# Eight mixed layers on eight cores: norms joined to the work behind them, window attention and its MLP in one program, clips on ScalarE

## The chip, the cores and the metric

The kernel runs on the 8 cores of one Trainium2 chip. Every core computes the whole network for two sequences of 256 tokens with 128 features; the cores exchange nothing. The metric is the device time of one execution in microseconds (us), which is that of the slowest core. Each core has TensorE (PE; its weight loads are shown as PEld), VectorE (DVE), ScalarE (ACT), GpSimd (POOL) and SyncE (SP), which here only issues transfers.

## The reference

Eight stages follow each other; each adds its result to the running array `x`, and all but the mixtures read a layer norm of it:

```
x = x + L0_attn_a(_layernorm(x))   # rms norms; softmax attention and a selective scan; silu MLP
x = x + L0_ffn(_layernorm(x))      # two layers: attention in a band of 64 tokens, GELU MLP
x = x + L0_attn_b(_layernorm(x))   # norms its input again; causal attention
x = x + L0_ffn(_layernorm(x))
x = x + L1_attn_a(_layernorm(x))   # causal attention, rotary
x = x + L1_ffn(_layernorm(x))      # mixture of 8 experts, the best 2; layer norm of the sum
x = x + L1_attn_b(_layernorm(x))   # attention by random features
x = x + L1_ffn(_layernorm(x))
```

The selective scan carries, for each of 128 features, 128 states over the tokens:

```
dA = jnp.exp(dt[:, :, None] * A)
h = dA * h + dt[:, :, None] * bt[:, None, :] * xt[:, :, None]
y = jnp.sum(h * ct[:, None, :], axis=-1)
```

A layer of `L0_ffn` takes a unit vector of each head's 64 queries and keys, `t / clip(norm(t), 1e-12)`, turns them by position, lets every token attend its own and the earlier 64 tokens, and adds the product with `wo`; then a norm and `a * gelu(g)` with 341 hidden features.

## The kernel before

Arrays lie with features on the 128 partitions and the 512 tokens of a core (two tiles of 256, one to a sequence) along the row. The kernel is a list of programs. Each is one block in which every engine has its own list of instructions, written by hand, in the order in which they run; engines of a program meet through semaphores that are waited for by count. At a program's end all engines meet at a barrier, so no instruction of the next starts before the last of this one is done. There are 65 programs. No planner orders anything: what stands in an engine's list is its order, and SP's list is the order in which transfers are issued.

Programs that this text speaks of:

- `norm_stage` (L183): centre (PE, L191), square (ACT, L213), mean (PE, L199), Ln and Exp (ACT, L219, L222) and scale (DVE, L236 to L249). It has 18 instances.
- `Weights.get` (L2923): a program in which SP waits for one group of weights and no engine does anything else; `start_late` (L2910) is one in which SP issues later groups.
- `l0_attn_a`: two norms (layer norm, then rms), projections (L312), `stack_stage` (L487), `attention_stage` (L637), `output_stage` (L918), gates of the scan (L2257), its time steps `delta` (L2324), the scan (L2488), output (L918), a norm and the silu MLP (`gated_mlp_stage`, L967).
- The scan works on 16 groups of 16 features and one sequence, two groups a trip. A unit holds 4 states of all groups' rows: PE spreads decays (L2503) and inputs (L2521) over the partitions, ACT takes the exponential (L2607) and copies (L2613), POOL or DVE multiplies by B (L2703, L2672), DVE scans 1024 columns (L2686). PE reads out with C (L2537, L2552). SP fetches decays, inputs, B and C of each group from scratch in memory, the first two groups at the program's start.
- The window program (L1333): PE projects, ACT and DVE form squares, the clip (DVE, L1561), Ln and Exp (L1487, L1489); DVE and POOL turn the vectors (L1567 to L1581 and L1655 to L1666), then 8 rounds of scores, softmax and values follow, `mix` (L1438) and adds (L1601, L1605). A norm program and the GELU MLP (L967) come behind each.
- `keep_busy` (L127, its products on L131): products of 256 columns whose result nobody reads, put where PE would idle.

## Time and profile before

| | |
|---|---|
| median of 3 runs | 987.43 us (982.99 to 994.24) |
| the profiled execution's own time | 988.16 us |
| its span on the slowest core, core 1 | 986.4 us |
| spans of the 8 cores | 973.2 to 986.4 us |
| busy share of core 1's span: PE, DVE, ACT, POOL | 81%, 57%, 51%, 30% |

The profile's page shows core 1. A row of a stretch gives its bounds and length, then how long PE, PEld, DVE, ACT and POOL were busy in it (and with how many instructions), the granted TensorE clock as a share of full speed, the mean busy share of the transfer engines and GB/s. Stretches in the rows below run from one program's end barrier to the next one's, unless the prediction says otherwise.

### The profile page before, as it was taken

To read this page: it belongs to the slowest core of one execution; us is meant where nothing else is said; L and a number is where in the kernel's file an instruction comes from. 1 tells how busy PE (TensorE), PEld (TensorE's weight loads), DVE (VectorE), ACT (ScalarE), POOL (GpSimd) and SP (SyncE) were. 2 spreads that over 40 slices of the span, in tenths; PEclk is the share of its full clock that TensorE was granted. 3 is DMA by queue.
4 is the path that set the end of the run, shared out by engine and by line. 5 is a ranking of instruction groups with operands and counts; after the bars stand their busy time and mean duration, and the time that the engine had idled before them with its cause. 6 is when DMAs were issued, how large, how long until landed. Compare 5 with 4: busy or idle time off the path is not lost. (4 is left out here: it accounts for less than half of the span.)

```text
span 986.4 us, 16716 instructions; the slowest of 8 cores (973.2 to 986.4 us)
## 1 busy us (share of the span) xinstructions
PE 801.1 (81%) x6377; PEld 548.8 (56%) x6377; DVE 561.7 (57%) x885; ACT 507.5 (51%) x940; POOL 294.9 (30%) x217
## 2 busy tenths in 40 slices
PE   4878178877878897898899889889788899777998
PEld 2544045555556465466654646646564587533876
DVE  1772499999944964963342593595364244254244
ACT  3444377877834663664435454555444482233830
POOL 0485088887820550460010271064011000000000
PEclk7989558898889999999888888999999999998999
DMA  9400211101011300300000210020040030000110
GB/s 282 158 2 1 74 45 25 26 29 33 18 46 59 86 2 1 86 2 1 1 1 2 51 36 1 17 70 1 23 154 1 1 87 1 1 1 0 48 40 11
DMA packets 20239, 37.53 MB, mean 38 GB/s; under 512 B 3904, under 2 KB 15808, under 8 KB 19392
## 3 DMA queue, kind: packets, MB, share of 16 engines
q1 hardware_dynamic: 20160, 36.46, 13.1%
q8 instruction: 51, 0.84, 0.3%
q14 instruction: 28, 0.23, 0.1%
HBM read 25.37 MB, written 1.61 MB: 27 GB/s over the span
## 5 line engine op out<-in xcount | busy, mean ns | idle before, releaser
L2703 POOL TENSOR_TENSOR arena<-arena 128x1024 f32<-128x1024 f32 x56 | 130.7, 2355 | 60.4 <-ACT arena L2613 60.4
L2686 DVE TENSOR_TENSOR_SCAN arena<-banks,arena 128x1024 f32<-128x1024 f32 x64 | 142.2, 2272 | 9.0 <-ACT banks L2607 7.2
L1655 POOL TENSOR_TENSOR arena<-arena 128x512 f32<-128x512 f32 x32 | 50.2, 1567 | 110.9 <-DMA arena<-arena 110.9
L2607 ACT ACTIVATE banks<-banks 128x1020 f32<-128x1020 f32 x64 | 64.5, 1008 | 30.9 <-PE banks L2503 30.0
L2503 PE MATMUL banks<-arena 128*128 128x255 bf16 x256 | 48.4, 323 | 30.8 <-DVE arena L2686 29.5
L452 DVE TENSOR_REDUCE arena<-banks 128x4 f32<-128x1024 f32 (+1 forms) x48 | 49.8, 1045 | 36.4 <-PE banks L439 30.7
L1158 ACT ACTIVATE arena<-banks,arena 128x256 f32<-128x256 f32 x128 | 55.8, 473 | 22.5 <-PE banks L1117 22.5
L131 PE MATMUL banks<-w_constants_bf 128*128 128x256 bf16 x429 | 61.8, 293 | 5.9 <-PEq L2923 3.3
L2613 ACT COPY arena<-banks 128x512 f32<-128x512 f32 x112 | 60.6, 598 | 11.6 <-PE banks L2521 11.5
L213 ACT ACTIVATE arena<-banks 128x256 f32<-128x256 f32 x30 | 11.5, 383 | 106.6 <-PE banks L191 105.5
L2521 PE MATMUL banks<-arena,w_ssm_scan 96*128 96x256 bf16 x256 | 48.3, 322 | 18.0 <-ACTq L2183 13.4
L1127 PE MATMUL banks<-arena 128*128 128x256 f32 x256 | 59.6, 389 | 0.0
L131 PEld LDWEIGHTS banks<-w_constants_bf 128*128 128x128 bf16 x429 | 44.4, 105 | 23.8 <-issue 13.7
L1117 PE MATMUL banks<-Z,arena 128*128 128x256 f32 x256 | 57.4, 380 | 0.0
L776 ACT ACTIVATE arena<-banks 128x1024 f32<-128x1024 f32 (+1 forms) x48 | 40.7, 880 | 31.5 <-PE banks L688 21.4
L1214 DVE TENSOR_TENSOR arena<-arena 128x256 f32<-128x256 f32 x128 | 43.3, 415 | 23.4 <-ACT arena L1158 11.9
L1127 PEld LDWEIGHTS banks<-arena 128*128 128x128 f32 x256 | 49.5, 195 | 8.2 <-issue 1.3
L2503 PEld LDWEIGHTS banks<-arena 128*128 128x128 bf16 x256 | 23.0, 110 | 53.2 <-DVE arena L2686 45.9
L1117 PEld LDWEIGHTS banks<-Z,arena 128*128 128x128 f32 x256 | 48.5, 190 | 6.9 <-issue 0.4
L1666 POOL TENSOR_TENSOR arena<-arena,w_constants 128x512 bf16<-128x512 f32 x32 | 37.0, 1156 | 31.3 <-DVE arena L1581 31.3
L2521 PEld LDWEIGHTS banks<-arena,w_ssm_scan 96*128 96x128 bf16 x256 | 29.3, 115 | 26.6 <-DVE banks L2657 14.1
L1581 DVE TENSOR_TENSOR arena<-arena 128x512 f32<-128x512 f32 x32 | 35.9, 1121 | 8.6 <-POOL arena L1661 8.0
(315 smaller groups left out, 1680.7 us busy)
## 6 DMA issues: line engine op xcount, KB each, us to landing
arena<-arena SPq DMA_DIRECT2D x48, 128.0 KB, 2.3
arena<-in_l_ffn SPq DMA_DIRECT2D x1, 4197.0 KB, 17.5
arena<-scratch_g SPq DMA_DIRECT2D x16, 256.0 KB, 7.3
w_l_ffn<-in_l_ffn SPq DMA_DIRECT2D x1, 3863.5 KB, 31.8
arena<-in_term_picks SPq DMA_DIRECT2D x2, 1536.0 KB, 12.6
arena<-arena SPq DMA_DIRECT2D x32, 64.0 KB, 2.0
w_l_attn_a<-in_l_attn_a SPq DMA_DIRECT2D x1, 1573.5 KB, 12.0
w_ssm_scan<-in_ssm_scan SPq DMA_DIRECT2D x1, 1545.5 KB, 21.3
```

Source lines behind the costliest of these rows:

```text
L131: pe.matmul(k.psum[:, bank, 0:256], k.cb["ident"], k.cb_first, start=True, stop=True)
L452: return dve.tensor_reduce(to, banks[:, :, :, 0:look_keys(n, causal)], AX_X, ALU.max)
L1117: pe.matmul(hbank[f], w1[:, e, f * 128:(f + 1) * 128], z[:, cols(i, u)], start=True, stop=True)\
L1127: last = pe.matmul(obank[u], w2[:, e, f, :], hid[u, e][:, f, :], start=False, stop=(e == EXPERTS - 1 and f == 3))
L1158: act.activation(hid[u, e][:, f, :], hbank[f], ACT.Relu, bias=b1[:, e, f:f + 1])\
L1655: pool.tensor_tensor(half[b][:, g, :], half[b][:, g, :], sin_w, ALU.mult).then_inc(sides[b].sem, 1)
L2503: last = pe.matmul(decay_bank[n % 2][:, i // 2, i % 2 * SEQ + 1:i % 2 * SEQ + SEQ], selected[dg][:, d * 128:d * 128 + 128], DS[par][:, d / ...
L2521: last = pe.matmul(ring(t, n, half)[:, i * SEQ:i * SEQ + SEQ], pick[0:96, d * 128:d * 128 + 128], US[par][0:96, :], start=True, stop=True)
L2607: act.activation(bank, bank, ACT.Exp).then_inc(decayed.sem, 1)
L2613: act.copy(buffer_of(t, n)[:, half * 512:half * 512 + 512], ring(t, n, half)).then_inc(copied.sem, 1)
L2686: dve.tensor_tensor_scan(own(n), line(decay_bank[n % 2]), own(n), 0.0, ALU.mult, ALU.add)\
L2703: pool.tensor_tensor(four(h[par][:, m * 1024:m * 1024 + 1024]), four(buffer_of(t, n)), Bs[par].unsqueeze(1).to_broadcast([128, 4, SEQ]), A ...
```

## The change

- `norm_stage` gives way to a class `Norm` whose instructions are put into the program that uses the norm. Users wait for each tile by itself (`norm.wait`).
- Two norms in a row become one with a constant that stands for both (`eps5_5`, `eps5_6`), in `attn_b` and at the start of `l0_attn_a`.
- Waits for weights go to the ends of other programs' SP lists (`take`); the programs of L2923 and L2910 go.
- In `l0_attn_a` the gates stand ahead of attention, the time steps are computed in the projection's program, scratch is sent from there, and in the stack program SP waits for it and issues the first two groups' fetches (`fetch_ahead`). POOL clears the readers there.
- The attention's output product moves into the scan's first trip. `spin` puts fillers ahead of the scan's input products. At the scan's end, POOL and DVE multiply the last 8 of 32 features' states by C and PE adds them up.
- Both window layers, their MLPs and the norms of one `l0_ffn` form one program. The clip becomes a Relu on ACT. The second layer's position factors are computed by DVE ahead of the first MLP.
- `keep_busy` uses constants that are there earlier, and stands in more places (gates, windows, random features, outputs).
- The carried bias (L899) and the preparation of the random features' program (L1831) join the programs behind them.

```diff
 def keep_busy(k, pe, bank, n):
-    if "constants_bf16" in k.weights.known:
-        for _ in range(n):
-            pe.matmul(k.psum[:, bank, 0:256], k.cb["ident"], k.cb_first, start=True, stop=True)
+    means = k.c["mean"].bitcast(BF16)
+    for _ in range(n):
+        pe.matmul(k.psum[:, bank, 0:256], means[:, 0:128], means, start=True, stop=True)
...
+class Norm:
+    def pe(self, pe, idle):
+        if self.center:
+            for t in range(TILES):
+                self.center_product(pe, t)
+        keep_busy(self.k, pe, idle, 3)
+        for t in range(TILES):
+            self.mean_product(pe, t)
+        keep_busy(self.k, pe, idle, 6)
...
             @block.sync
             def _(sp):
+                beside.deltas.wait_sent(sp)
+                beside.loads.fetch_ahead(sp)
...
+        pe.wait_ge(squares[0].sem, squares[0].at("clip0"))
+        keep_busy(k, pe, 2, 8)
+        maxima(0)
...
+        mix(0)
+        values(rounds[-1])
+        pe.wait_ge(added.sem, added.at("shifted0"))
+        mlp.norm.center_product(pe, 0)
+        keep_busy(k, pe, 2, 8)
+        mix(1)
+        mlp.norm.mean_product(pe, 0)
+        keep_busy(k, pe, 2, 4)
+        pe.wait_ge(added.sem, added.at("shifted1"))
+        mlp.norm.center_product(pe, 1)
+        keep_busy(k, pe, 2, 4)
+        mlp.norm.mean_product(pe, 1)
+        mlp.pe(pe, added)
...
-            def clip(b, g):
-                dve.wait_ge(projected[b].sem, projected[b].at(f"ss{g}"))
-                dve.tensor_scalar(sq[b][:, g, :], own_bank[b][g], TINY, None, ALU.max).then_inc(rotated[b].sem, 1)
+        def clip(b, g):
+            act.wait_ge(projected[b].sem, projected[b].at(f"ss{g}"))
+            act.activation(sq[b][:, g, :], own_bank[b][g], ACT.Relu, bias=k.c64["minus_tiny"]).then_inc(squares[b].sem, 1)
...
-            pe.wait_ge(ready.sem, ready.at(4))
...
-            def inputs(t, n):
+            def spin(to, n):
+                for _ in range(n):
+                    pe.matmul(to, k.c["mean"].bitcast(BF16)[:, 0:128], k.c["mean"].bitcast(BF16), start=True, stop=True)
+            def inputs(t, n, idle=0):
...
+                    spin(ring(t, n, half)[:, 0:SEQ], idle)
...
+                        inputs(t, n + 2, idle=0 if 2 <= m < 6 else (1 if m == 7 else 3))
+                    if first and n == 1:
+                        outputs()
...
-            read_last(24, 32)
             turn(trips, 0, trips - 1)
+            pe.wait_ge(weighted_pool.sem, weighted_pool.at(1))
+            for d in range(24, 28):
+                add_up(d)
...
-        norm_stage(k, f"n{n}a", k.X, [(k.Z, None, None)], True, "eps5")
-        norm_stage(k, f"n{n}b", k.Z, [(k.H, w["g"], None)], True, "eps5")
-        softmax_attention(k, f"attn{n}", k.H, w["wq"], w["wk"], w["wv"], True, k.Z)
+        softmax_attention(k, f"attn{n}", k.H, w["wq"], w["wk"], w["wv"], True, k.Z,
+                          norm=(k.X, [(k.H, w["g"], None)], True, "eps5_5"))
```

Three places show how instructions move. The first is DVE's list at the head of a window layer, where the sequence 0's vectors are formed; before:

```order
L1557 COPY arena<-banks 128x512 x2
L1561 TENSOR_SCALAR arena<-banks 128x512 x2
L1567 TENSOR_TENSOR arena<-arena 128x512
L1577 TENSOR_TENSOR arena<-arena 128x512
L1581 TENSOR_TENSOR arena<-arena 128x512
L1557 COPY arena<-banks 128x512
```

and in the change ACT's list there, L1717 being the clip, L1722 and L1725 Ln and Exp:

```order
L1708 COPY arena<-banks 128x512
L1709 ACTIVATE arena<-banks 128x512
L1712 ACTIVATE arena<-arena 128x512
L1717 ACTIVATE arena<-banks,w_l_ffn 128x512 x2
L1722 ACTIVATE arena<-arena,w_l_ffn 128x512
L1725 ACTIVATE arena<-arena,w_l_ffn 128x512
```

The clips leave DVE's list, where they stood between the copies and the turning, and stand in ACT's between squares and Ln.

The second is DVE at the end of a layer's attention: L1601 and L1605 are its adds, L238 and L247 the norm's scale, L1553 the next layer's position factors; before:

```order
L1601 TENSOR_TENSOR H<-banks,Y 64x256
L1601 TENSOR_TENSOR H<-banks,Y 64x255
L1605 TENSOR_TENSOR Y<-banks,Y 128x256
L1333 UNCONDITIONAL_BRANCH
L225 UNCONDITIONAL_BRANCH
L238 SCALAR_TENSOR_TENSOR arena<-banks,w_l_ffn,arena 128x256
L247 TENSOR_SCALAR Z<-arena,w_l_ffn 128x256
```

and in the change, where L1843 and L1849 are the adds, L335 and L342 the scale, L1949 the factors and L1452 the MLP's product:

```order
L1843 TENSOR_TENSOR H<-banks,Y 64x256
L1843 TENSOR_TENSOR H<-banks,Y 64x255
L335 SCALAR_TENSOR_TENSOR arena<-banks,w_l_ffn,arena 128x256
L342 TENSOR_SCALAR Z<-arena,w_l_ffn 128x256
L1849 TENSOR_TENSOR Y<-banks,Y 128x256
L335 SCALAR_TENSOR_TENSOR arena<-banks,w_l_ffn,arena 128x256
L342 TENSOR_SCALAR Z<-arena,w_l_ffn 128x256
L1949 TENSOR_SCALAR arena<-w_l_ffn 128x256 x4
L1452 SCALAR_TENSOR_TENSOR arena<-banks,w_l_ffn,arena 128x256 x2
```

The branches, which are program ends, are gone, and tile 0's scale stands ahead of tile 1's last add.

The third is SP around the scan's start, in the change (L591 ends the stack program, L3269 opens the scan's; before, these fetches stood behind the branch that opens the scan):

```order
L696 UNCONDITIONAL_BRANCH
L2515 DMA arena<-scratch_u 32x256 x3
L2521 DMA arena<-scratch_d 16x2x256 x8
L2527 DMA arena<-scratch_b 128x256
L2531 DMA arena<-scratch_c 128x256
L2515 DMA arena<-scratch_u 32x256 x3
L2521 DMA arena<-scratch_d 16x2x256 x8
L2527 DMA arena<-scratch_b 128x256
L2531 DMA arena<-scratch_c 128x256
L591 UNCONDITIONAL_BRANCH
L3269 UNCONDITIONAL_BRANCH
L3275 DMA arena<-Z 128x256 x2
```

Attention's program lies between them now, and SP has no instruction in it.

## Rows read from the trace of the kernel before

**Rows 1.** All cores: span, mean granted clock.

```profile
core 1: 986.4 us, clock 0.900
core 3: 973.2 us, clock 0.940
core 7: 985.7 us, clock 0.917
```

**Rows 2.** Stretches of core 1: bounds and length, busy time of each engine, clock, transfers.

```profile
7.14:19.23 12.09, 5.58 (x12) 3.37 (x12) 2.58 (x6) 6.15 (x13) 0.00 (x0) 0.78 1.01 319
19.60:32.68 13.08, 9.49 (x32) 6.54 (x32) 6.22 (x14) 5.57 (x14) 2.56 (x4) 0.82 1.03 351
88.43:91.50 3.07, 2.62 (x14) 2.02 (x14) 0.85 (x2) 0.00 (x0) 0.00 (x0) 1.00 0.00 0
100.21:113.71 13.50, 2.49 (x8) 1.14 (x8) 7.01 (x20) 6.65 (x15) 0.00 (x0) 0.59 0.30 97
312.52:312.91 0.39, 0.00 (x0) 0.00 (x0) 0.00 (x0) 0.00 (x0) 0.00 (x0) 1.00 0.00 0
```

**Rows 3.** The scan and the output behind it, core 1, same columns.

```profile
125.52:282.41 156.89, 125.33 (x1593) 85.94 (x1595) 149.91 (x78) 124.12 (x195) 129.51 (x56) 0.83 0.11 27
282.41:289.93 7.52, 4.58 (x210) 3.76 (x201) 0.00 (x1) 0.74 (x2) 0.00 (x0) 0.81 0.01 2
289.93:294.87 4.94, 3.33 (x10) 2.08 (x10) 0.85 (x2) 0.00 (x0) 0.00 (x0) 0.50 0.59 174
```

**Rows 4.** DVE in time at the scan's start: start, length, operation [idle before, releaser].

```profile
122.15 1.29 DVE L2672 TENSOR_TENSOR arena<-banks,arena 128x512 f32<-128x512 f32 x2 [5.53 <-DMA arena<-scratch_b]
125.52 2.29 DVE L2686 TENSOR_TENSOR_SCAN arena<-banks,arena 128x1024 f32<-128x1024 f32 x1 [2.07 <-ACT banks L2607]
```

**Rows 5.** The scans as a group: busy, mean ns, idle before by releaser.

```profile
L2686 DVE TENSOR_TENSOR_SCAN arena<-banks,arena 128x1024 f32<-128x1024 f32 x64 | 142.2, 2272 | 9.0 <-ACT banks L2607 7.2 <-POOL arena L2703 1.2
```

**Rows 6.** A window program, its head, then norm and MLP behind it, stretches of core 1.

```profile
318.64:378.02 59.38, 49.08 (x376) 32.01 (x376) 42.68 (x68) 33.55 (x64) 27.19 (x20) 1.00 0.15 37
320.79:343.87 23.08, 18.27 (x86) 10.33 (x86) 21.46 (x30) 14.36 (x26) 11.18 (x9) 1.00 0.39 92
378.02:394.26 16.24, 13.95 (x65) 10.79 (x65) 7.36 (x16) 7.87 (x14) 0.00 (x0) 0.89 0.00 1
```

**Rows 7.** The clips and ACT's Ln in that program, as groups.

```profile
L1561 DVE TENSOR_SCALAR arena<-banks 128x512 f32<-128x512 f32 x8 | 5.2, 680 | 0.3 <-PE banks L1347 0.3
L1487 ACT ACTIVATE arena<-arena 128x512 f32<-128x512 f32 x8 | 5.0, 622 | 1.3 <-DVE arena L1561 1.3
```

**Rows 8.** All engines in time from that program's last add to the next layer.

```profile
377.20 0.42 DVE L1605 TENSOR_TENSOR Y<-banks,Y 128x256 f32<-128x256 f32 x1
...
382.84 1.28 ACT L115 ACT_TABLE_LOAD   x1
...
385.13 0.47 ACT L1000 ACTIVATE arena<-banks,w_l_ffn 128x256 f32<-128x256 f32 x1 [1.00 <-PE banks L976]
...
389.44 0.47 ACT L1000 ACTIVATE arena<-banks,w_l_ffn 85x256 f32<-85x256 f32 x1 [0.39 <-PE banks L976]
...
394.40 3.69 PE L1339 MATMUL banks<-H,w_l_ffn 128*128 128x256 f32 x16 [1.31 <-PEq L967]
```

**Rows 9.** Two programs ahead of the random features: norm, preparation; stretches of core 1.

```profile
851.58:856.14 4.56, 3.60 (x23) 2.76 (x23) 0.85 (x2) 2.44 (x6) 0.00 (x0) 1.00 0.01 4
856.14:858.01 1.87, 0.45 (x2) 0.29 (x2) 1.24 (x6) 0.00 (x0) 0.00 (x0) 1.00 0.00 0
```

**Rows 10.** A low clock: core 1, then core 3; last a window program inside it, core 1.

```profile
465.50:626.00 160.50, 144.00 (x1065) 90.53 (x1064) 77.36 (x133) 74.93 (x140) 31.36 (x39) 0.81 0.06 14
465.50:626.00 160.50, 136.20 (x1125) 91.19 (x1124) 86.59 (x154) 80.79 (x152) 31.16 (x39) 0.99 0.06 14
554.02:618.24 64.22, 58.22 (x376) 36.73 (x376) 42.16 (x68) 33.44 (x64) 27.14 (x20) 0.81 0.14 34
```

**Rows 11.** The fillers as a group over the whole execution, from the page.

```profile
L131 PE MATMUL banks<-w_constants_bf 128*128 128x256 bf16 x429 | 61.8, 293 | 5.9 <-PEq L2923 3.3
```

More of the change, by code:

```diff
@@ L921, in _ @@
             pe_s.prime(pe)
+            for n, (w, b) in enumerate(carried):
+                last = pe.matmul(k.psum[:, 2, 0:1], w, b, start=(n == 0), stop=(n == len(carried) - 1))
+            if carried:
+                last.then_inc(carry.sem, 1)
             for i in range(TILES // 2):
@@ L929, in _ @@
             keep_busy(k, pe, 7, 6)
+        @block.sync
+        def _(sp):
+            k.weights.start_late(sp, late)
+            if carried:
+                k.weights.take(sp, *AFTER_WINDOWS)
         @block.vector
@@ new lines, in sync @@
+    def sync(sp):
+        for b in seqs:
+            for own in together[b]:
+                for g in own:
+                    if g % 2:
+                        sp.wait_ge(rotated[b].sem, rotated[b].at(f"cp{g}"))
+                    else:
+                        sp.wait_ge(squares[b].sem, squares[b].at(f"cp{g}"))
+                which = slice(own[0], own[-1] + 1)
+                for n in range(4):
+                    sp.dma_start(half[b][rows(n), which, :], raw[b][rows(n ^ 1), which, :])\
+                        .then_inc(swapped[b][own[0]].sem, 16)
@@ new lines, in factors, with window_layers_stage @@
+    def factors(dve):
+        for m, (scale, partner) in enumerate(((w["qs"], w["qp"]), (w["ks"], w["kp"]))):
+            cols = slice(m * SEQ, (m + 1) * SEQ)
+            for to, of, by in ((cos_w, "cos", scale), (sin_w, "sin", partner)):
+                dve.tensor_scalar(to[:, cols], tables[of][:, cols], by, None, ALU.mult).then_inc(cleared.sem, 1)
+    return tensor, scalar, vector, gpsimd, sync, factors, mlp
+def window_layers_stage(k, first, second):
+    one = window_layer(k, **first)
+    two = window_layer(k, earlier=one[6], **second)
+    with k.nc.Block() as block:
@@ L1528, in _ @@
[L1528 to L1544 removed]
+            one[1](act)
@@ L1682, in _ @@
-            low(1, 3)
+            one[3](pool)
+            two[3](pool)
         @block.sync
         def _(sp):
-            for b in seqs:
-                for own in together[b]:
-                    for g in own:
-                        if g % 2:
-                            sp.wait_ge(rotated[b].sem, rotated[b].at(f"cp{g}"))
-                        else:
-                            sp.wait_ge(squares[b].sem, squares[b].at(f"cp{g}"))
-                    which = slice(own[0], own[-1] + 1)
-                    for n in range(4):
-                        sp.dma_start(half[b][rows(n), which, :], raw[b][rows(n ^ 1), which, :])\
-                            .then_inc(swapped[b][own[0]].sem, 16)
+            one[4](sp)
@@ L2260, in _ @@
             pe_s.prime(pe)
+            norm.pe(pe, 7)
+            k.weights.wait(pe, "l0_attn_a")
             for i in range(TILES):
+                norm.wait(pe, i)
                 x = xn[:, tok(i, TILE)]
@@ L2275, in _ @@
             act_s.prime(act)
+            norm.act(act)
             k.load_table(act, SIGMOID_SET)
+            k.weights.wait(act, "l0_attn_a")
+            act.wait_ge(ready.sem, ready.at(1))
             for i in range(TILES):
@@ new lines, in _ @@
+            act.activation(variance, variance, ACT.Ln, bias=k.c["eps5"]).then_inc(root.sem, 1)
+            act.wait_ge(root.sem, root.at("ln"))
+            act.activation(variance, variance, ACT.Exp, scale=-0.5).then_inc(root.sem, 1)
+            deltas.take_ranks(act)
+            squares(0)
+            deltas.sizes(act)
+            roots(0, "q")
+            deltas.exponential(act, 0)
+            roots(0, "k")
+            deltas.logarithm(act, 0)
+            deltas.exponential(act, 1)
@@ L2433, in _, with scan_stage @@
-            for n in range(2):
-                sp.wait_ge(sent[n].sem, sent[n].at(96 * (TILES // 2)))
-                sp.wait_ge(whole[n].sem, whole[n].at(16))
-    k.arena.used = at
-def scan_stage(k, name, xh, w, cst, selected, out, big):
+            deltas.send(sp, B, C)
+            k.weights.take(sp, "term_picks", "constants_bf16")
+def scan_stage(k, name, xh, w, cst, selected, loads, project, put_in, out, big):
     nc = k.nc
```

1424 lines of the change are left out of this document (907 added, 517 removed).

## The prediction

> **What bounds the kernel now.** I read the table of cores first: core 1 ends last, at 986.4 us, core 7 only 0.7 us before it, core 3 13 us earlier [rows 1]. The profiled execution took 988.16 us, 1.8 more than its span and 0.7 more than the median, so the sum below is taken from 988.2 and 0.7 of it is given back at the end. Then I cut core 1's span at the programs' ends and read each stretch by itself, since no engine bounds the whole. Three kinds of time show. In the scan DVE is the bound: 64 scans of 2272 ns are 145 us [rows 5], and DVE is busy 149.91 of the 156.89 us from the first scan on, with 7 us of gaps [rows 3]. In the window programs PE is busy 49.08 of 59.38 us, but their head belongs to DVE, 21.46 of 23.08 us [rows 6]. Between these lie small programs in which one chain of dependent instructions runs and nothing fills the rest: two norms and a weight wait at the start take 12.09 us with no engine over 6.15 [rows 2], a norm 4.56 [rows 9], an empty wait 0.39 [rows 2]. The change works on all three kinds, mostly the last.
>
> **The change part by part**, as savings on core 1.
>
> *Front of the first stage: 12.* The projection (13.08) and the time steps (13.50) become one program [rows 2]. In the second PE is busy 2.49 us and its clock is 0.59; DVE and ACT, 7.01 and 6.65, carry it. Together DVE has 13.2 us and ACT 12.2 of work, the chain of the projection leaves gaps, so I take 20.2 for both: 6.4 saved (bounds: 0 if they run end to end, 13 if all is hidden). The attention's output program goes, 3.07; its two adds, 0.85 of DVE in the same row, land in the scan where DVE is the bound, so 2.2. Three empty waits go, 1.1. The two norms at the start become one inside the gates: the rms half is some 4.8 us of the 12.09, but transfers run at a share of 1.01 all through that stretch, and the weights set the time at which the gates can start. I take 1.9 with the wait at the start. Preparation of the gates: 0.3.
>
> *The scan: 13.7.* Before, its program opens at 113.71, where that of the time steps ends [rows 2], DVE's first feed waits 5.53 us for B from scratch, and the first scan stands at 125.52 [rows 4]: 11.81 us of lead. With the first two groups fetched during the stack program, a whole attention program earlier, the lead is the start of a program, an input product and what lies between feed and scan, 3.37 [rows 4]: 4.1. So 7.7 are saved. Cover: SP has nothing else in the stack program, and waits there for the scratch to land; if that were late, the stack's end would be, and the price is paid back there. Then the gaps: 7.2 us of DVE's 9.0 idle before scans is ACT's exponential coming late, and ACT's waits on PE [rows 5]; 2.07 of it is the first scan's. PE's clock is 0.83 on average in the scan [rows 3]. The new fillers are to hold it up: I take 6 saved (bounds 0 and 7); what is late next is POOL's product, 1.2 us so far [rows 5]. The tail after the last scan, 7.52 us [rows 3], has 64 small products fewer but three multiplications and a clear more; I take 0, between 1.5 gained and 1.5 lost.
>
> *Output and MLP of the first stage: 3.9.* Issue of late weights and output product take 4.94 us at a clock of 0.50 [rows 3]. Without the program for the issue and with the product at full clock (the same kind of program took 3.07 for four products where this one has two [rows 2]), 1.9. The norm ahead of the MLP loses a barrier and the wait of one tile for the other, 2.0.
>
> *Window layers: 42.6 in two stages.* (a) Eight clips of 680 ns leave DVE [rows 7], where DVE is busy 93% of the head [rows 6]: up to 5.4 us. They cost ACT eight times some 0.63, the length of its other 512-column passes [rows 7]; ACT is busy 14.36 of those 23.08 us [rows 6], so it has room, but the clip now stands in the same queue as squares, Ln and Exp. I take half, 2.8 a layer (bounds 0.5 and 4). (b) From layer one to layer two: the norm and MLP took 16.24 [rows 6], from the last add at 377.62 to the next layer's first product at 394.40, 16.8 [rows 8]. In the change tile 0's centre stands ahead of the second sequence's mix, so its norm is over when the mix is. Tile 1's chain (centre, square, mean, Ln, Exp: about 2.3 us) ends at 380, the table load of 1.28 [rows 8] at 381.2, where the first GELU stood at 385.13: 3.9. The six GELUs, 0.86 apart before (4.31 for five) [rows 8], were paced by PE; now PE is ahead and ACT and DVE pace them at about 0.55: 1.6. The next layer begins after tile 0 and without a barrier: 1.7. Sum 7.2. (c) At the stage's end the same without the last item but with the other barrier: 7.0. (d) The first norm joined: 1.3, and a wait of 0.39 once. So 5.6 + 7.2 + 7.0 + 1.3 = 21.1, 21.5 the first time.
>
> *The second attention: 6.5.* One of two norms, 4.56 at full clock [rows 9], two empty waits of 0.39, and a barrier with the wait of one tile for the other, 1.2. *The third: 3.4*: issue, wait, bias and a barrier. *Mixtures: 1.5* for a joined norm in each. *Random features: 4.9*: the preparation, 1.87, a wait, 0.4, and 2.7 for its joined norm and the fillers, an estimate from the 2.0 of the MLP's norm above.
>
> Sum: 12 + 13.7 + 3.9 + 42.6 + 6.5 + 3.4 + 1.5 + 4.9 = 88.5. 988.2 − 88.5 − 0.7 = **899 us**, with 885 to 915 as this case's own range.
>
> **A rule that speaks against the change.** Core 1 ran at 0.81 from 465.5 to 626 us where core 3 had 0.99 [rows 10]; a window program took 64.22 us in it, against 59.38 outside [rows 6, 10], 8% more. Ahead of it core 1 had run a window program at 1.00 and a norm with its MLP at 0.89 [rows 6], and core 3 had run the same programs. I leave the stretch as it is in the sum. By that rule more fillers and fewer gaps would bring more such time; that is the second rival.
>
> **Rivals.**
> 1. *The 0.81 stretch doesn't come back on the core that ends last.* It is in core 1's own time, 160.5 us at 8% more, some 12 us. Core 7, with a mean clock of 0.917 against core 1's 0.900 [rows 1], would then end last, and I take for it what I take for core 1. 899 − 11 = 888. 12%.
> 2. *The limit reaches further.* After the scan 696 − 63 = 634 us are left, of which 160 run at 0.81 already: 474 × 8% = 38, so 937. For it: denser products everywhere. Against: core 3, with the same products, has a mean clock of 0.940 [rows 1]. 10%.
> 3. *The window stages give only their barriers.* ACT, with clips, squares, Ln and Exp in one queue, releases DVE no earlier, and GELU waits as before. Then 42.6 shrinks to some 8: 934. For it: Ln waited for the clip for only 1.3 us in all [rows 7]. 10%.
> 4. *The scan's fillers take PE's slack.* Some 160 of them at 293 ns [rows 11] are 47 us, where PE idles 31.6 of 156.89 [rows 3]: 15 lost and the 6 not won, 920. For it: the low clock doubles what a filler takes. Against: at the full clock the other products shrink too. 6%.
> 5. *Slower.* PE falls to the half level in the window layers and stays there: the 49.08 busy us at 1.00 [rows 6] become 98, so a layer takes 41 us more than forecast. 88 us are eaten at 2.2 layers; with three of four, 1022. For it: the level is 0.50 where PE mostly idles [rows 3]. Against: even the head, with PE busy 18.27 of 23.08, held 1.00 [rows 6]. 2%.
>
> **How the numbers follow.** The forecast has 60%, the rivals 12, 10, 10, 6 and 2. The range from 876 to 936 holds the forecast with its bounds and rivals 1, 3 and 4, and leaves out most of rival 2 and all of 5. The runs before spread over 1.1%, so about 1% is what tells a change from none. Faster by over 1% are all cases but rival 5: 0.96; within 1%, where several rivals fall together, 0.02; slower 0.02.
>
> **What would show it.** In the trace after: the first scan about 4 us after its program opens, and no idle on the DMA; gaps between scans under 1 us in sum and a clock near 1.00 in the scan; the first GELU 3 to 4 us after the last add of the second sequence, where it was 7.5; a program of both window layers at about 137 us with its joined norms (twice 56.6, 9.6 and 9.4 for the MLPs, 4.4); no stretch where no engine is busy. Wrong it would be if the window head is still 23 us long, or if cores show 0.81 over most of the second half.

## The result: 904.4 us against 986.4, ratio 0.916

| | before | changed |
|---|---|---|
| median | 986.39 us (982.99 to 994.24, 4 runs) | 904.38 us (904.25 to 981.11, 4 runs) |
| ratio, 95% interval | | 0.9158, [0.909, 0.9226] |
| the profiled execution's own time, its span | 988.16, 986.4 (core 1) | 904.48, 902.4 (core 2) |

In two of the changed kernel's five recorded executions, 981.11 and 935.43 us, all of cores 4 to 7 had lower mean granted clocks (0.81 to 0.93), and the ratio and the profile are taken from the others. The forecast was 899 us, 876 to 936.

The cores of the changed kernel: span and mean granted clock.

```profile
core 1: 902.2 us, clock 0.966
core 2: 902.4 us, clock 0.962
core 3: 896.6 us, clock 0.971
core 7: 896.8 us, clock 0.973
```

All cores now lie between 896.6 and 902.4 us; before, 973.2 to 986.4 [rows 1]. Cores 0 and 1 had the 0.81 stretch [rows 10], cores 2 to 7 had none, and in this profile no core has one. The half level became rarer on all of them too: by the clock records of the two profiles a core spent 118 to 166 us at 0.50 before and spends 49 to 70 us there now, so a part of what the stretches below save is time at a higher clock. I compare core 1 for the time, and the mean of cores 2 to 7 for what the edits did by themselves. Savings in us, cut at the same points of the program:

| stretch | forecast | core 1 | mean of cores 2 to 7 |
|---|---|---|---|
| start to the scan's end (front 12, scan 13.7) | 25.7 | 20.3 | 24.3 |
| output and MLP of the first stage | 3.9 | 5.2 | 5.1 |
| window layers, two stages | 42.6 | 38.7 | 34.6 |
| second attention | 6.5 | 14.5 | 6.5 |
| third attention | 3.4 | 3.2 | 3.8 |
| mixtures | 1.5 | −0.9 | 0.0 |
| random features | 4.9 | 3.2 | 5.5 |
| sum | 88.5 | 84.2 | 79.8 |

The edits gave 80 where 88.5 were forecast, and 8 of the missing 8.7 lie in the window layers. Core 1 also lost its 0.81 stretch: 8.0 in the second attention and 5.4 in the second window stage, 13 in all beside the other cores. The two errors have opposite signs; that 899 came so close is luck to that extent.

### The profile page after: what moved, and what is told of

The parts are those of the page before. It is cut to its first block and busy times, and to the rows that moved or that the text cites. A ratio compares the mean times of both kernels' runs of the same rounds, so it can differ in the third digit from the quotient of the medians.

```text
span 902.4 us, 16439 instructions; the slowest of 8 cores (896.6 to 902.4 us)
## 1 busy us (share of the span) xinstructions
PE 781.1 (87%) x6457; PEld 548.1 (61%) x6457; DVE 538.5 (60%) x852; ACT 521.6 (58%) x962; POOL 301.2 (33%) x223
## 5 line engine op out<-in xcount | busy, mean ns | idle before, releaser
L131 PE MATMUL banks<-w_constants_norm 128*128 128x256 bf16 x473 | 65.6, 280 | 9.3 <-PEq L2791 5.9
L131 PEld LDWEIGHTS banks<-w_constants_norm 128*128 128x128 bf16 x473 | 46.8, 101 | 27.2 <-issue 15.3
L3004 PE MATMUL banks<-arena 128*128 128x255 bf16 x256 | 41.3, 287 | 20.6 <-DVE arena L3233 17.7
L886 ACT ACTIVATE arena<-banks 128x1024 f32<-128x1024 f32 (+1 forms) x48 | 40.2, 879 | 28.5 <-PE banks L798 19.8
L3028 PE MATMUL banks<-arena,w_ssm_scan 96*128 96x256 bf16 x256 | 45.9, 284 | 2.4 <-ACTq L2482 1.5
L3004 PEld LDWEIGHTS banks<-arena 128*128 128x128 bf16 x256 | 21.1, 101 | 38.8 <-DVE arena L3233 35.5
L1830 DVE TENSOR_REDUCE arena<-banks 128x2 f32<-128x256 f32 x64 | 28.4, 485 | 21.3 <-PE banks L1584 21.3
L1809 DVE TENSOR_TENSOR arena<-arena 128x512 f32<-128x512 f32 x32 | 37.0, 1178 | 5.2 <-ACT arena L1717 3.8
L607 PE MATMUL banks<-arena 128*128 128x256 bf16 x288 | 34.5, 273 | 3.3 <-DVE arena L665 3.3
```

The costliest lines, as they stand in the source:

```text
L131: pe.matmul(k.psum[:, bank, 0:256], means[:, 0:128], means, start=True, stop=True)
L3004: last = pe.matmul(decay_bank[n % 2][:, i // 2, i % 2 * SEQ + 1:i % 2 * SEQ + SEQ], selected[dg][:, d * 128:d * 128 + 128], DS[par][:, d / ...
L3028: last = pe.matmul(ring(t, n, half)[:, i * SEQ:i * SEQ + SEQ], pick[0:96, d * 128:d * 128 + 128], US[par][0:96, :], start=True, stop=True)
```

## The profile after

Stretches of core 1, columns as before: gates with their norm; projection and time steps; the scan; output; norm and MLP; the first stage of window layers in one program.

```profile
7.69:27.33 19.64, 14.88 (x57) 10.82 (x57) 6.08 (x17) 7.99 (x14) 0.00 (x0) 0.83 1.01 328
27.33:50.15 22.82, 12.42 (x40) 7.84 (x40) 13.14 (x34) 12.48 (x31) 4.06 (x5) 0.76 0.57 193
105.43:269.66 164.23, 137.35 (x1864) 101.61 (x1864) 152.18 (x87) 126.66 (x200) 133.31 (x60) 0.97 0.10 24
269.66:271.86 2.20, 1.76 (x10) 1.26 (x10) 0.85 (x2) 0.00 (x0) 0.00 (x0) 1.00 0.17 34
271.86:287.02 15.16, 13.76 (x67) 11.00 (x67) 5.89 (x14) 7.92 (x16) 0.00 (x0) 1.00 0.54 162
287.03:427.48 140.45, 129.62 (x917) 88.23 (x917) 90.36 (x154) 95.04 (x178) 54.58 (x41) 0.99 0.13 31
```

Projection and time steps took 26.58 in two programs [rows 2] and take 22.82 in one: 3.8 saved of the 6.4 forecast; DVE's 13.14 and ACT's 12.48 are the work that was counted, so the chain leaves more gaps than I took. The gates' program shows why the start gave little. DVE, then PE, core 1, in time:

```profile
15.28 0.48 DVE L335 SCALAR_TENSOR_TENSOR S<-banks,w_l_attn_a,arena 128x256 f32<-128x256 f32 x1 [14.38 <-DMA w_l_attn_a<-in_l_attn_a]
...
16.26 1.19 PE L2611 MATMUL banks<-S,w_l_attn_a 128*128 128x256 f32 x2 [3.31 <-issue]
```

The joined norm's last step, the scale by weights (L335), waits for them until 15.28, as its two predecessors did with a wait of their own [rows 2]; PE stands still for 3.3 us. Transfers still run at a share of 1.01, so here the edit took instructions out of a stretch that the transfers set.

The scan. DVE's first feed and first scan in time, then the 64 scans as a group:

```profile
106.85 1.29 DVE L3213 TENSOR_TENSOR arena<-banks,arena 128x512 f32<-128x512 f32 x2 [0.91 <-PE banks L3028]
110.19 2.29 DVE L3233 TENSOR_TENSOR_SCAN arena<-banks,arena 128x1024 f32<-128x1024 f32 x1 [2.06 <-ACT banks L3144]
```

```profile
L3233 DVE TENSOR_TENSOR_SCAN arena<-banks,arena 128x1024 f32<-128x1024 f32 x64 | 140.8, 2265 | 3.3 <-ACT banks L3144 3.2
```

The feed no longer waits for a transfer, where it had 5.53 us of that [rows 4]; the first scan stands 4.76 us after the program's start (110.19 − 105.43), 11.81 before, and 4.1 in the forecast. Idle time before scans fell from 9.0 to 3.3 us [rows 5], and the clock in the program is 0.97. Both terms are there: 7.05 and 5.7 against 7.7 and 6. The tail lost about 1.5 us, the bad end of its range.

A window layer's head, a stretch of the same length from the first copy as in rows 6, and four rows in time that end with the values' projection:

```profile
293.30:316.36 23.06, 19.02 (x92) 10.96 (x92) 17.45 (x23) 19.04 (x34) 12.64 (x10) 1.00 0.39 92
```

```profile
297.00 0.69 DVE L1809 TENSOR_TENSOR arena<-arena 128x512 f32<-128x512 f32 x1 [1.28 <-ACT arena L1717]
...
311.21 0.72 ACT L1725 ACTIVATE arena<-arena,w_l_ffn 128x512 f32<-128x512 f32 x1
...
311.84 1.41 ACT L1717 ACTIVATE arena<-banks,w_l_ffn 128x512 f32<-128x512 f32 x2
...
313.30 1.55 PE L1563 MATMUL banks<-w_l_ffn,H 128*128 128x512 f32 x3 [0.78 <-ACT arena L1717]
```

DVE went from 21.46 us busy to 17.45, ACT from 14.36 to 19.04, and the head is as long as it was: PE's L1563 stands 20.0 us after the first copy (293.30), its predecessor L1357 stood 19.8 after it, behind DVE's clip:

```profile
340.63 1.98 PE L1357 MATMUL banks<-w_l_ffn,H 128*128 128x512 f32 x4 [1.07 <-DVE arena L1561]
```

Between 295 and 313.3 ACT has one pass behind the other; the last two clips come behind the Ln and Exp of other groups, and PE waits for them as it waited for DVE's clips. The bound moved from one engine to the other.

From the last add of the second sequence to the next layer, in time: last add, table load, first and last GELUs, next layer's first product.

```profile
349.64 0.42 DVE L1849 TENSOR_TENSOR Y<-banks,Y 128x256 f32<-128x256 f32 x1
...
351.22 1.28 ACT L115 ACT_TABLE_LOAD   x1
352.52 0.84 ACT L1437 ACTIVATE arena<-banks,w_l_ffn 128x256 f32<-128x256 f32 x2
...
354.82 0.95 ACT L1437 ACTIVATE arena<-banks,w_l_ffn 128x256 f32<-128x256 f32 x2 [0.28 <-DVE arena L1452]
...
358.78 1.46 PE L1545 MATMUL banks<-H,w_l_ffn 128*128 128x256 f32 x6
```

From that add's end (350.06) to the first GELU 2.5 us pass, where it was 7.5; the six GELUs take 3.25 us from the first's start to the last's end, 4.78 before; the next layer begins 8.7 us after the add where it was 16.8 [rows 8]. (The add itself stands later now, since tile 0's scale goes ahead of it.)

The mixture. PE in time, then the 3.4 us behind it, core 1:

```profile
748.08 0.67 PE L1242 MATMUL banks<-Y,arena 8*128 8x256 f32 x2 [1.95 <-DVE arena L1332]
748.67 5.62 PE L1244 MATMUL banks<-arena 128*128 128x256 f32 x17
```

```profile
749.40:752.80 3.40, 3.40 (x9) 2.69 (x8) 3.40 (x11) 0.00 (x0) 0.00 (x0) 0.50 0.00 0
```

After 1.95 us of idle PE (the same idle time stood there before the change) the clock falls to half for 3.4 us. On most cores this happened only in the second mixture before; now it happens in both, on all eight.

## The experiments

The runs are from several chips, on which the kernel before took 986.4 to 1009.7 us in the median. Where a microsecond or two is at stake, the rows of a stretch decide, not the whole time.

**One part undone at a time, from the changed kernel.** The clips back on DVE, in their old places:

```diff
-            act.activation(sq[b][:, g, :], own_bank[b][g], ACT.Relu, bias=k.c64["minus_tiny"]).then_inc(squares[b].sem, 1)
+            dve.tensor_scalar(sq[b][:, g, :], own_bank[b][g], TINY, None, ALU.max).then_inc(rotated[b].sem, 1)
```

> The changed kernel with the eight clips of each window layer back on DVE, in the order of the kernel before; all else as changed. Theory A (the clip's move is worth little, since the product for the values waits for the last clip of sequence 1 at the same moment in both, 20 us after the layer's first copy): from the first copy to the first mix 48.8 us again instead of 47.5 in the first layer of a stage and 48.5 in the second, 2 to 4 us in all, so 906 to 908 us. Theory B (the prediction's term, 2.8 a layer): 11 us more, 915. Theory C (ACT is now the bound and DVE the better place): same or faster than 904.

907.54 us (906.75 to 907.69), 3.2 above the changed kernel. Its two window stages, core 1:

```profile
284.41:428.11 143.70, 129.71 (x917) 88.54 (x917) 99.27 (x170) 86.37 (x162) 53.93 (x41) 0.99 0.13 30
491.85:633.92 142.07, 128.14 (x917) 87.51 (x917) 99.70 (x170) 86.30 (x162) 54.06 (x41) 1.00 0.13 31
```

9 us of DVE come back per stage and the stage is 3.2 and 0.7 longer than with the clips on ACT (140.45, 141.42): a clip term of 0.3 to 1.6 a layer instead of 2.8. Theory A.

The scan without its fillers:

```diff
             def spin(to, n):
-                for _ in range(n):
-                    pe.matmul(to, k.c["mean"].bitcast(BF16)[:, 0:128], k.c["mean"].bitcast(BF16), start=True, stop=True)
+                return
```

> The changed kernel without the fillers ahead of the scan's input products (152 products of 256 columns); all else as changed. Theory A (they hold PE's clock up and so the exponentials come in time): mean clock of the scan's program back from 0.95 to 0.97 towards 0.81 to 0.83, idle of DVE before scans from 3.3 back to 8 or 9 us, time 909 to 911. Theory B (the gaps went because the loads and the start are out of the way): idle stays near 3 us, time 904. Theory C (they take PE's slack): 2 us or more faster.

910.87 us (908.91 to 913.9). The scan's program and its scans, core 1:

```profile
103.57:273.83 170.26, 134.56 (x1712) 93.38 (x1712) 153.46 (x87) 126.99 (x200) 133.39 (x60) 0.86 0.09 23
```

```profile
L3232 DVE TENSOR_TENSOR_SCAN arena<-banks,arena 128x1024 f32<-128x1024 f32 x64 | 142.2, 2273 | 7.9 <-ACT banks L3143 5.1 <-POOL arena L3257 2.4
```

Theory A: without them the clock is 0.86, the scans wait 4.6 us more, and the program is 6.0 longer. 152 fillers (1864 − 1712 products) cost less than they bring.

The first two groups' fetches at the scan's start again:

```diff
                 beside.deltas.wait_sent(sp)
-                beside.loads.fetch_ahead(sp)
...
+            loads.fetch_ahead(sp)
             straight(0)
```

> The changed kernel with the first two groups' fetches (26 transfers) at the start of the scan's list on SP instead of in the stack program; all else as changed. Theory A (the lead of the scan was these transfers): first scan 11 to 12 us after the program opens instead of 4.8, the stack program at most 1 us shorter, time 910 to 912. Theory B (the lead was the wait of all engines for the clears): first scan within 6 us, time 904 to 906.

909.89 us (909.48 to 910.08). DVE's first feed:

```profile
110.47 1.29 DVE L3212 TENSOR_TENSOR arena<-banks,arena 128x512 f32<-128x512 f32 x2 [6.85 <-DMA arena<-scratch_b]
```

The wait for B is back, the first scan stands 10.7 us behind the program's start (103.12), and the program takes 170.19: 6.0 of the 7.05 that the lead had gained. Theory A.

The two window layers in two programs, all else in place:

```diff
-            one[0](pe)
-            two[0](pe)
...
+            one[0](pe)
...
+    with k.nc.Block() as block:
+            two[0](pe)
```

> The changed kernel with each stage of two window layers cut into two programs, a barrier between the first layer with its MLP and the second; all else as changed. Theory A (what fusing gives is that the second layer starts on tile 0 and without a barrier): first GELU to next layer's first product 7.7 to 8.3 us instead of 6.3, two stages, 3 to 4 us in all, 907 to 908. Theory B (a barrier alone, some 0.4): 905. Theory C (the gain of 17 us a stage hangs on it): 915 or more.

904.68 us (903.74 to 904.79); 73.06 and 67.90 in place of 140.45. The time is theory B's, but the mark that theory A named is there. First GELU and the next layer's first product, core 1:

```profile
351.05 0.84 ACT L1437 ACTIVATE arena<-banks,w_l_ffn 128x256 f32<-128x256 f32 x2
...
358.78 3.48 PE L1545 MATMUL banks<-H,w_l_ffn 128*128 128x256 f32 x15 [1.31 <-PEq L1958]
```

They lie 7.73 us apart, on every core, where the changed kernel has 6.26: fusing the two layers is worth 1.5 us a stage. On core 1 the stage is only 0.5 longer, since its second layer, which in the changed kernel holds 3.4 us at half clock, stays at 1.00 here and takes 47.47 instead of 48.47 us from first copy to first mix.

Tile 0's centre behind the second mix instead of ahead of it:

```diff
-        pe.wait_ge(added.sem, added.at("shifted0"))
-        mlp.norm.center_product(pe, 0)
         keep_busy(k, pe, 2, 8)
         mix(1)
+        pe.wait_ge(added.sem, added.at("shifted0"))
+        mlp.norm.center_product(pe, 0)
         mlp.norm.mean_product(pe, 0)
```

> The changed kernel with tile 0's centre product behind the second sequence's mix instead of ahead of it, in all four window layers; everything else in its place, the fillers too. Theory A (the order of the tiles is a part of what the transition gained): the mean of tile 0 and the centre of tile 1 now stand behind one another on PE after the mix, and ACT's Ln and Exp of tile 0 stand ahead of tile 1's square, so the first GELU comes 0.7 to 1.5 us later than the 11.71 us after the mix of the first sequence that the changed kernel shows; four layers give 3 to 6 us: 907 to 910, a window program 142 to 143.5. Theory B (the first GELU waits for the table load behind tile 1 alone, and only the lost barrier and the wait for all tiles made the gain): under 1.5 us in all, 904 to 906, the first GELU at 11.7 to 12.0.

902.79, 904.78 and 904.97 us in three of seven executions; in the other four, 911.54 to 951.72 us, cores 4 to 7 had lower mean clocks than the rest, and the profile, of the one of 911.54, shows stretches at 0.81 there (more on those below). The first GELU stands 12.53 us after the mix of the first sequence instead of 11.71, in all four layers: 0.8 each, as A had it. But the time is B's: the stages took 142.13 and 141.70 on core 1, and 141.03 and 140.99 on core 3, so 1.8 to 2.0 of the 3.3 arrive there, and none is seen in the time. The rest was given back ahead of it: in the second stage the clock stays at 1.00 on core 3, where the changed kernel has two drops to half and 0.98. So the order of the tiles is 0.8 us of each transition; no run takes away by itself the rest of it, a norm that starts without a barrier ahead of it and without the wait for both tiles.

**What the fillers are worth.** No filler anywhere in the changed kernel (`keep_busy` and `spin`, and eight more of the same kind in the scan):

```diff
-    means = k.c["mean"].bitcast(BF16)
-    for _ in range(n):
-        pe.matmul(k.psum[:, bank, 0:256], means[:, 0:128], means, start=True, stop=True)
+    return
```

> The changed kernel without any filler (neither those of the scan nor those of all other programs). Theory A (fillers pay all over): the scan as without its own, 170 us, and 5 to 15 us more in norms, windows and random features by stretches at half clock, 915 to 925 us. Theory B (they only pay in the scan): 910 to 912. On stretches at 0.81: if the fillers keep these away, mean clocks of single cores fall under 0.91 in some runs and window programs of both layers reach 148 us; if not, no core shows one.

932.91 us (932.9 to 933.1), ratio to before 0.9246 [0.9228, 0.9264]: 28.5 us slower than with fillers, more than either theory had. Scan, output of the second attention, the time of the random features and the first window stage, core 1:

```profile
105.09:275.44 170.35, 134.34 (x1704) 93.20 (x1704) 153.49 (x87) 126.80 (x200) 133.44 (x60) 0.85 0.08 23
498.52:503.20 4.68, 3.75 (x8) 2.52 (x8) 0.85 (x2) 0.00 (x0) 0.00 (x0) 0.50 0.00 0
792.55:847.95 55.40, 40.82 (x230) 21.73 (x230) 24.30 (x40) 18.52 (x34) 0.00 (x0) 0.81 0.00 1
294.92:434.75 139.83, 124.49 (x848) 81.70 (x848) 91.37 (x154) 94.93 (x178) 55.40 (x41) 0.98 0.13 31
```

The loss is wherever small programs meet (the output runs wholly at half clock, 4.68 where the same kind of program took 3.07 at full clock [rows 2]) and in the scan; the first window stage, dense by itself, loses nothing and is even 0.6 shorter. The mean clocks of the cores are 0.900 to 0.913, from drops to half alone: no core of the profile has a stretch at 0.81, so it is not the fillers that keep these away. Against the 986.4 of the kernel before, which has fillers of its own, 53.5 us stand without any filler.

Sixteen fillers in each mixture, in the hole of 1.95 us:

```diff
                     pe.wait_ge(dve_s.sem, dve_s.before(i, f"out{u}"))
+                    if u == 1:
+                        keep_busy(k, pe, 6, 16)
```

> The changed kernel with 16 more fillers in each mixture, ahead of the second half's first weighted product, where PE waits 1.95 us; all else as changed. Theory A (that wait makes the clock fall to half for 3.4 us in both mixtures and costs 1.7 us each): mixture programs of 64.6 us at a clock of 1.00 instead of 66.3 at 0.97, 901 us. Theory B (the fall comes from elsewhere): 66.3 and 904. Theory C (the fillers delay the product behind them): 67 or more.

898.69 us (897.52 to 899.19). PE at the hole, and the mixture's program, core 1:

```profile
740.53 1.91 PE L131 MATMUL banks<-w_constants_norm 128*128 128x256 bf16 x16
742.55 0.69 PE L1244 MATMUL banks<-Y,arena 8*128 8x256 f32 x2
```

```profile
693.37:757.90 64.53, 62.28 (x301) 52.88 (x301) 27.39 (x90) 30.32 (x71) 0.00 (x0) 1.00 0.11 34
```

64.53 at 1.00 where it was 66.42 at 0.97: 1.9 a mixture, theory A. With its norm program of 5.25 a mixture takes 69.8 now, 0.85 less than the first one before the change with its norm and wait (70.62), and that is what the joined norm was to give (0.75). The time fell by 5.7, the mean of the cores by 4.9: 3.5 in the mixtures, 1.3 in the front and 0.4 in the scan, which the edit doesn't touch and which differ from run to run.

More of the same: 28 fillers in the gates, 12 in the projection, 10 in the stage norms, 8 in the random features' norm, on top of the mixtures':

```diff
             norm.pe(pe, 7)
+            keep_busy(k, pe, 7, 28)
             k.weights.wait(pe, "l0_attn_a")
```

> The changed kernel with more fillers: those of the mixtures as in the run on them (5.7 us), 28 in the gates' program where PE waits for weights, 12 in the projection's first half, 10 in the norms behind the mixtures and 8 in the norm ahead of the random features. Theory A (front and random features lose by half clock too): gates' program 2 us and random features 2 us shorter, 893 to 896. Theory B (the front waits for weights and DVE, not for PE): only the mixtures' part and random features, 897 to 899.

897.93 us (896.95 to 897.99), ratio to before 0.9012 [0.8956, 0.9069]. It is the fastest version found, but only 0.8 below the last one, near theory B. On core 1 the gates take 17.44 at full clock and not 19.64, but from the start to the scan the cores take 102.8 in the mean, as with the mixtures' fillers alone: behind the gates stands the chain of DVE and ACT. What came is 1.0 in the random features.

The same with the second sequence's clips on DVE, to share the head between two engines (DVE's steps for it; ACT's lose the clips):

```diff
-"cp1 cp3 cos0 cos1 qk0 cos2 cos3 qk1 qk2 qk3"
+"cp1 cp3 clip0 clip1 clip2 clip3 cos0 cos1 qk0 cos2 cos3 qk1 qk2 qk3"
```

> The run on more fillers, and of each window layer's eight clips the four of sequence 1 on DVE, those of sequence 0 on ACT. Theory A (the product for the values waits for the last clip, which stands behind Ln and Exp in ACT's list; DVE has gaps of 0.6 to 1.2 us there): 0.5 to 1.5 us a layer, 2 to 6 us under the run on more fillers. Theory B (that clip waits for PE's sum of squares on either engine): within 1.5 us of it. Theory C (DVE's chain to POOL is held up): slower.

909.3 us (908.87 to 910.66), 11.4 slower: theory C. The second window stage of core 2, and there the products with which PE turns DVE's row maxima, then the same group in the changed kernel, core 2:

```profile
492.12:640.49 148.37, 134.58 (x917) 90.74 (x917) 94.37 (x162) 90.48 (x170) 54.89 (x41) 0.95 0.13 29
```

```profile
L1596 PE MATMUL banks<-w_constants,arena 128*128 128x128 f32 x32 | 6.3, 279 | 6.8 <-DVE arena L1840 6.8
```

```profile
L1592 PE MATMUL banks<-w_constants,arena 128*128 128x128 f32 x32 | 6.2, 275 | 3.2 <-DVE arena L1830 3.2
```

The four clips of 683 ns stand in DVE's list among the maxima of the rounds already under way; PE waits 6.8 us for those where it waited 3.2, which is about half of what the stage is longer, and its clock falls to 0.95. All clips on DVE cost 3, all on ACT nothing, half on each 11: the place in the list counts for more than the sum of an engine's work.

**One part done alone, from the kernel before.** The clips on ACT there:

```diff
-                dve.tensor_scalar(sq[b][:, g, :], own_bank[b][g], TINY, None, ALU.max).then_inc(rotated[b].sem, 1)
+                act.activation(sq[b][:, g, :], own_bank[b][g], ACT.Relu, bias=k.c64["minus_tiny"]).then_inc(squares[b].sem, 1)
```

> The kernel before with one part of the change alone: the eight clips of each window layer on ACT, in the order that the change gives ACT's list; programs, norms and fillers as before. Theory A (the move alone gives what taking it back cost, 3 to 4 us over four layers): window programs at full clock of 58.0 to 58.8 us instead of 59.35 to 59.4. Theory B (2.8 a layer, and the fused program hid it): 56.6. Theory C (ACT holds the layer up without the rest of the change): 59.4 or more.

1007.29 us against 1009.7 for before on that chip, ratio 1.0004 [0.9829, 1.0178]: the times spread too widely to tell. The window programs that ran at full clock took 57.93 to 58.05 us where rows 6 show 59.38: 1.3 a layer. Theory A, and the same size that undoing it showed.

**Where the 0.81 stretch comes from.** The kernel before with the changed kernel's filler operands:

```diff
-    if "constants_bf16" in k.weights.known:
...
-            pe.matmul(k.psum[:, bank, 0:256], k.cb["ident"], k.cb_first, start=True, stop=True)
+        means = k.c["mean"].bitcast(BF16)
...
+            pe.matmul(k.psum[:, bank, 0:256], means[:, 0:128], means, start=True, stop=True)
```

> The kernel before whose fillers multiply the constant 1/128 by itself, as the changed kernel's do, in place of the identity by identity and ones; nothing else. Theory A (the data of the fillers decide whether stretches at a clock of 0.81 come): mean clocks of all cores above 0.92 and no window program over 61.5 us, times about 12 us or more below those of the kernel before on the same chip. Theory B (they come with the order of the programs, or by chance): mean clocks of single cores under 0.91 and window programs of 64 us as in the kernel before, same time.

1009.45 us (982.97 to 1010.32; before: 1009.7). In the profile cores 2 and 3 had such a stretch from 395 to 557 us, cores 6 and 7 one from 700 to 862. Theory B: with these data in the fillers the stretches come as well.

The kernel before with 14 fillers at the end of each window program, so that the norm behind it stays at full clock:

```diff
             mix(1)
+            keep_busy(k, pe, 2, 14)
```

> The kernel before with 14 more fillers at the end of PE's list in each window program, so that PE does not idle over the barrier into the norm behind it; nothing else. In the traces of the kernel before each stretch at 0.81 begins 8 to 10 us after a rise from half clock in that norm, inside the GELU MLP. Theory A (the fall to half ahead of the MLP's dense run is what brings these stretches): norms behind window programs at 1.00 and 5.4 us, no core at 0.81 in the runs, times of 960 to 975 us, 15 us and more under the kernel before on the same chip. Theory B (only the norms gain): 1.3 us for each of four norms, stretches at 0.81 as often as before, 5 us less. Theory C: neither.

989.28 us, ratio 0.9944 [0.9879, 1.0009]. A norm behind a window program on core 1, and the third window program:

```profile
453.28:458.66 5.38, 3.61 (x23) 2.76 (x23) 1.61 (x4) 3.72 (x7) 0.00 (x0) 1.00 0.01 3
543.27:607.35 64.08, 58.92 (x390) 37.59 (x390) 42.92 (x68) 33.44 (x64) 26.98 (x20) 0.83 0.14 34
```

The norm keeps full clock and takes 5.38, where it took 6.68 at 0.74, yet cores 0 and 1 fall to 0.81 at 548 and stay there until 707. That rules theory A out; the 1.3 us and the stretches are as theory B has them, and its 5 us cannot be told from none. A fall to half ahead of a stretch isn't needed either: in the run with the clips alone, cores 6 and 7 fall to 0.81 at 390 and at 628 us, after 68 and 67 us at full clock on core 6.

The last piece came unasked, from the run with tile 0's centre moved. Core 5, where its PE waits for weights at the start; core 5 in the scan; core 7 in the same stretch:

```profile
13.20:17.40 4.20, 0.52 (x2) 0.51 (x3) 1.49 (x4) 0.78 (x1) 0.00 (x0) 0.81 0.92 312
```

```profile
130.00:200.40 70.40, 66.81 (x841) 48.70 (x843) 70.03 (x38) 58.82 (x93) 59.62 (x26) 0.81 0.11 32
```

```profile
130.00:200.40 70.40, 61.61 (x899) 45.95 (x897) 69.76 (x39) 59.92 (x95) 62.62 (x27) 1.00 0.13 30
```

Cores 4 and 5 go to 0.81 at 13 to 15 us, with PE busy for half a microsecond of four, and leave it at 200; cores 6 and 7 have a stretch at the end. So the changed kernel can have it too, and in the first 4.2 us of it hardly a product ran. Of the profiles, all four of the kernel before and its variants show such stretches on one or two pairs of cores; of the ten of the changed kernel and its variants, one. The clocks of the executions say more: in eight of the 44 of the changed kernel and its variants the mean clock of cores 4 to 7 lies under that of cores 0 to 3 by 0.02 to 0.14. So the stretches became rarer and did not go. What starts one, and why they became rarer, is open.

## Why the forecast held, step by step

- **Right in mechanism and size:** the scan's lead (7.7 forecast, 7.05 measured, 6.0 of it by the fetches), its gaps (6; 5.7, of which the fillers hold 4.6), the second attention (6.5; 6.5 on the cores without a 0.81 stretch), the third (3.4; 3.8), the first norm of a window stage (1.7; 1.6 to 2.0), output and MLP (3.9; 5.1), random features (4.9; 5.5).
- **Right in mechanism, with the clock's help in size, the transition from layer one to two:** 7.2 taken. On core 3 the time from the mix of the first sequence to the next layer's first copy went from 26.96 to 19.90, 7.1 less, but core 3 had 3.4 us at half clock in the norm between. With the fillers that hold full clock there the kernel before takes 25.87 on core 3, so 6.0 are left to the edits: 1.5 for the second layer's start without a barrier and on tile 0 (1.7 forecast), 0.8 for the order of the tiles, and about 3.7 for the joined norm and MLP, which the rows in time show and no run has taken away.
- **Mis-sized, the clips:** 2.8 a layer taken, between bounds of 0.5 and 4; 1.36 and 0.34 measured on core 1, a mean of 1.5 on cores 2 to 7, some of that from fewer clock drops, and 1.3 alone at full clock. The step that failed is "ACT has room": 14.36 of 23.08 us busy was an average. The clips had to come between squares and Ln of the same group, and there ACT became the chain. Ln's small wait for clips (1.3 us in a program [rows 7]), which rival 3 named, was the better guide: taking DVE's clip away removes only what somebody waits for. Four layers at 1.3 to 1.5 less make about 5.5 of the missing 8.7.
- **Mis-sized, the stage's end:** 7.0 taken; 6.5 on core 1 but 4.4 on core 3. I had read it from core 1, whose norm behind the second layer ran at a clock of 0.74 (6.68 us); on core 3 it ran at full clock. A saving that is partly a clock drop exists only on the cores that had the drop.
- **Mis-sized, the front:** 12 taken; 8.3 on core 1 and 11.2 on cores 2 to 7. Projection and time steps gave 3.8 and not 6.4, and the start is held by the weights' transfer.
- **Missed, the mixtures:** 1.5 taken, nothing came (core 1 lost 0.9). The norm's 0.85 was there, and a fall to half clock of 1.9 in the first mixture ate it.
- **Left as it was, the 0.81 stretch:** in the executions compared it was gone, and gave core 1 its 13 us; no edit is shown to have done that. That was rival 1, which by itself would have given 888; with the 8.7 that the edits fell short, the slowest core came out at 902.4. I had given it 12%. It should have had more, since the stretch stood on two cores of eight and a run of before at 982.99 was among those shown.
- Rival 2 did not come in the profile: the window stages run at 0.98 to 1.00. The Trainium skill ("TensorE: Matmul & The Clock Gate", Part 1) has a whole die fall to 13/16 with dense products on three cores. The level is the 0.81 seen here; the reach is not, in these profiles: pairs of cores, while the rest of the die, with the same products, stays at 1.00, and denser products did not bring more of it. In the execution of 981.11 us, which has no profile, a whole die was low: the mean clocks of cores 4 to 7 are 0.812 to 0.837. Rival 4 did not come either: with 152 fillers PE is busy 137.35 of 164.23 us and the scan gains. Its price was misread: 293 ns is the length of one filler, and they overlap; 429 of them kept PE busy for 61.8 us [rows 11], 144 ns each, so 160 are 23 us and not 47.
- Rival 3 was half true: ACT did release DVE no earlier (1.28 us of DVE's idle ahead of L1809 is the clip's), but GELU no longer waited.
- Rival 5 did not come. The row that it leaned on has PE busy for 3.33 of 4.94 us [rows 3], so PE did not mostly idle there.
- Of the signs that the prediction named, the first scan (4.76 us after its program's start), the clock in the scan (0.97) and the first GELU (2.5 us after the last add) came. The gaps between scans are 3.3 us in sum and not under 1; the term had left 3 of the 9.0, so sign and sum did not agree. The program of both window layers takes 140.45 and not 137. A window head still as long as before, 23 us, was named as a sign of being wrong, and it came: that is the clips' term.

## What to carry to other kernels

When work moves to an engine with room, look for the room at that place in its list: count what stands between the moved instruction and the one that is waited for, not the engine's busy share. With a norm and its MLP joined to the program ahead, 2.5 us instead of 7.5 passed from the last add to the first GELU; joining whole layers behind that gave 1.5 more a stage, of which a drop of the clock took back most on core 1. A hole of 2 us on PE was worth 16 fillers where the clock dropped behind it, and on the other hand a saving read on a core whose clock had dropped is to be read again on one whose clock had not.

## What the runs showed of the hardware

- Stretches at 0.81 come on pairs of cores (0 and 1, 2 and 3, 4 and 5, 6 and 7), which fall and rise together. In the kernel before and its three variants each lasted 158.7 (548.4 to 707.1) to 161.9 us (699.7 to 861.6), drops to half inside it counted, at quite different places of the program and with norms and attention running on behind its end. In the changed kernel's variant one lasted 187.2 (13.2 to 200.4), and one ran from 843.6 to the end of the program.
- They cost what PE bounds and little else: a window program 64.08 for 59.38, but the scan, which DVE bounds, took 163.60 on core 5 at a mean clock of 0.88 (0.81 until 200) and 161.56 on core 1 at 0.98. Without fillers, with drops to half, the scan lost more: 170.26 at 0.86.
- An idle PE of 1.95 us in the mixture was followed by 3.4 us at half clock, and cost 1.9 us of the program's time, about as much as the hole itself. A hole of the same length was there in the kernel before, whose first mixture had such a drop on one core of eight.
- Fillers are worth 28.5 us in 904 in this kernel of many small programs, and nothing in its first window stage, which is dense.
